# Three out products begun in advance of the last modes, z pairs in other steps, and weight loads in another order

## The diff under test

Three products ("pre") sum the first 8 of 12 channel blocks of out products 0, 1 and 2 in steps 2, 2 and 3, and the out products later add the last four and the earlier state. They wait for the first two groups of modes by a semaphore of their own. The second z pair goes from step 5 to step 1, the third from step 13 to step 18. The spreading of B and C and the loads of the pooled values come before weight load 3 of the slot in place of load 2.

```diff
+PRE_STEP = [2, 2, 3]
+PRE = 2 * MT
-Z_STEP = [n for n in (0, 5, 13, GN_STEP + 1, LN_STEP, IN_STEP[-1] + 1) for _ in range(2)]
+Z_STEP = [n for n in (0, 1, 18, GN_STEP + 1, LN_STEP, IN_STEP[-1] + 1) for _ in range(2)]
...
             if here:
                 todo += [("z", m) for m in on(n, Z_STEP)]
+            if back and here:
+                todo += [("pre", j) for j in on(n, PRE_STEP)]
             if back:
                 todo += [("out", j) for j in on(n, BACK_STEP)]
...
-                    if n == 2 and t.here is not None:
-                        spread(t.s, t.h)
                     if n == 2 and t.back is not None:
                         load_s(h, 0)
                         load_s(h, 1)
-                    if n == 2 and t.here is not None and t.front is not None:
+                    if n == WR and t.here is not None:
+                        spread(t.s, t.h)
+                    if n == WR and t.here is not None and t.front is not None:
                         load_pr(t, s, h, 0)
                         load_pr(t, s, h, 1)
...
-            def product(t, e, ksteps, lhs, rhs, plus=None):
+            def product(t, e, ksteps, lhs, rhs, plus=None, begun=0):
                 k, uses = t.bank(*e)
-                pe.wait_ge(mm_free[k], FREE + uses)
-                for n in range(ksteps):
+                if not begun:
+                    pe.wait_ge(mm_free[k], FREE + uses)
+                for n in range(begun, ksteps):
...
+                if kind == "pre":
+                    if i == 0:
+                        pe.wait_ge(yhat_part, (GROUPS - 1) * s)
+                    w = weights(t, "out", i)
+                    k, uses = t.bank("out", i)
+                    pe.wait_ge(mm_free[k], FREE + uses)
+                    for n in range(PRE):
+                        pe.matmul(mm_ps[:, k, 0:TOK], w[:, n * P:(n + 1) * P], us[:, hf, n * TOK:(n + 1) * TOK],
+                                  start=(n == 0), stop=False)
...
-                to_modes(dve, o, along_y(tmp, MT * HB), along_y(uv, MT * HB), yhat_ready if g == GROUPS - 1 else None)
+                to_modes(dve, o, along_y(tmp, MT * HB), along_y(uv, MT * HB), yhat_ready if g == GROUPS - 1 else yhat_part)
```

More of the change, by code:

```diff
@@ L142 @@
 SIZES_LAG = 2
-Z_STEP = [n for n in (0, 5, 13, GN_STEP + 1, LN_STEP, IN_STEP[-1] + 1) for _ in range(2)]
+Z_STEP = [n for n in (0, 1, 18, GN_STEP + 1, LN_STEP, IN_STEP[-1] + 1) for _ in range(2)]
 assert DT_STEP[0] < STEPS - 2
-assert all((m - NZ) * NQ + 7 <= n <= m * NQ + 2 for m, n in enumerate(Z_STEP))
+assert all((m < NZ or (m - NZ) * NQ + 7 <= n) and n <= m * NQ + 2 for m, n in enumerate(Z_STEP))
 def on(n, steps):
@@ L176, in __init__ @@
         every = [e for todo in self.steps for e in todo]
-        self.product = {e: i for i, e in enumerate(e for e in every if e[0] != "xp")}
+        self.product = {e: i for i, e in enumerate(e for e in every if e[0] not in ("xp", "pre"))}
         self.chunks, self.at = [], []
@@ L185, in __init__ @@
                     self.at += [n] * len(begun)
-                elif kind in ("out", "xp"):
+                elif kind == "pre":
+                    self.chunks.append(("out", i, ("out", i)))
+                    self.at.append(n)
+                elif kind == "xp" or kind == "out" and ("out", i) not in [c[:2] for c in self.chunks]:
                     self.chunks.append((kind, i, (kind, i)))
@@ L598, in layers @@
     skips = sem("skips")
-    yhat_ready = sem("yhat_ready")
+    yhat_ready, yhat_part = sem("yhat_ready"), sem("yhat_part")
     cgrp_sum, cgrp_read = sem("cgrp_sum"), sem("cgrp_read")
@@ L922, in state_before @@
                         return chunk4(lds[:, c % 2, :])[:, :, i % JC, :]
-                    product(t, e, KI, lambda n: w[:, n * P:(n + 1) * P], lambda n: us[:, hf, n * TOK:(n + 1) * TOK], state_before)
+                    product(t, e, KI, lambda n: w[:, n * P:(n + 1) * P], lambda n: us[:, hf, n * TOK:(n + 1) * TOK], state_before,
+                            PRE if t.here is not None and i < len(PRE_STEP) else 0)
                 if kind == "pe":
@@ L1325, in run @@
                                 step_sizes(s, h, g)
-            per = 7 + 4 + 2 + 7 + 1 + KI + KI + 8 * (KI // MT) - 1
+            per = 7 + 4 + 2 + 7 + 1 + KI + KI + 7 * (KI // MT)
             each_slot(run, lambda a, b: o.loop(a, b, HALVES * per))
```

## The computation

```python
x = x + _L0_conv_ref(_gn(x), ...)      # and L1, L2, L3 alike; _gn: group norm, 32 groups
# one layer:
xp = x.reshape(B, C, 3, H // 3, 3, W // 3).mean(axis=(3, 5))       # 9 tokens an image
tok = xp.reshape(B, C, 9).transpose(0, 2, 1) @ pe_w + pe_b
h = (tok - mu) / jnp.sqrt(var + LN_EPS) * ln_g + ln_b
xs, z = split(h @ in_w)                                            # 1536 channels each
xc = silu(conv1d(xs, conv_w, 3 taps, per channel) + conv_b)
dbc = xc @ xproj_w                                                 # step rank 48, B 16, C 16
delta = softplus(dbc[:, :48] @ dtproj_w + dtproj_b)
s = exp(delta * A) * s + delta * B * xc                            # recurrence over the tokens
y = (s * C).sum(states) + xc * D_param
out = (y * silu(z)) @ out_w                                        # back to 2048 channels
out = bilinear resize of out from 3 x 3 to 24 x 12
```

## Baseline

| what | value |
|---|---|
| median time of 3 runs | 4439.25 us (4436.82 to 4441.06) |
| profiled execution | 4446.52 us, span 4444.8 us |
| PE busy | 3111.0 us, 70% |
| DVE busy | 3348.8 us, 75% |
| ACT busy | 1574.4 us, 35% |
| POOL busy | 1915.9 us, 43% |
| mean granted TensorE clock | 0.806 of full speed |

### One profiled run, no edit

One profiled execution on the slowest core, in us unless ns is written; L12 is line 12 of the kernel. 1 busy time (PEld: TensorE's weight loads), 2 busy tenths in 40 slices (PEclk: granted clock), 3 DMA queues, 4 the chain that ended last, 5 costly groups with the idle time before them and its releaser, 6 DMA issues. The chain is left out here.

```text
span 4444.8 us, 41912 instructions
## 1 busy us (share of the span) xinstructions
PE 3111.0 (70%) x12866; PEld 2258.6 (51%) x12866; DVE 3348.8 (75%) x3164; ACT 1574.4 (35%) x2921; POOL 1915.9 (43%) x1134
## 2 busy tenths in 40 slices
PE   7767765664868869879869779769759167555564
PEld 5545554443646647657647557547637144223232
DVE  6999999249886886886886886886887924565564
ACT  5545543045444345444344444444434400000000
POOL 0000000028686676677677677677667830000000
PEclk9888887776989989989889889879879577555555
DMA  7455452443568568468469469458547337999999
GB/s 305 181 237 214 184 242 121 129 140 89 137 189 225 134 179 229 130 192 231 125 180 242 128 180 245 128 170 239 132 141 207 85 103 286 423 423 423 423 423 397
DMA packets 246093, 954.51 MB, mean 215 GB/s; under 512 B 15552, under 2 KB 85696, under 8 KB 237712
## 3 DMA queue, kind: packets, MB, share of 16 engines
q1 hardware_dynamic: 175264, 649.95, 40.0%
q0 software_dynamic: 36848, 151.38, 17.0%
q10 hardware_dynamic: 33792, 151.00, 8.2%
HBM read 635.83 MB, written 184.32 MB: 185 GB/s over the span
## 5 line engine op out<-in xcount | busy, mean ns | idle before, releaser
L1295 DVE TENSOR_TENSOR_SCAN st<-dA,work_ps 128x1152 f32<-128x1152 f32 x384 | 980.8, 2554 | 234.9 <-ACT dA L1095 110.2
L899 PE MATMUL mm_ps<-us,wring 128*128 128x288 f32 x3072 | 784.9, 413 | 331.8 <-DVE us L296 322.2
L818 POOL TENSOR_TENSOR st<-st,bc 128x1152 f32<-128x1152 f32 x288 | 784.2, 2723 | 360.5 <-DVE st L1295 360.5
L1095 ACT ACTIVATE dA<-xr,neg_a 128x256 f32<-128x256 f32 x1536 | 652.6, 500 | 665.6 <-DVE st L1295 617.5
L899 PEld LDWEIGHTS mm_ps<-us,wring 128*128 128x128 f32 x3072 | 592.6, 194 | 506.1 <-DVE us L296 226.7
L899 PE MATMUL mm_ps<-hid,wring 128*128 128x288 f32 x2304 | 631.0, 437 | 140.0 <-DVE us L1247 63.4
L401 PE MATMUL sums<-xb,st_con 128*128 128x288 f32 x2048 | 531.9, 425 | 207.8 <-DMA xb<-x_dram 207.8
L899 PEld LDWEIGHTS mm_ps<-hid,wring 128*128 128x128 f32 x2304 | 474.2, 207 | 294.5 <-issue 124.4
L401 PEld LDWEIGHTS sums<-xb,st_con 128*128 128x128 f32 x2048 | 407.9, 200 | 331.4 <-issue 214.1
L1486 DVE TENSOR_TENSOR xa<-xa,acc 128x1152 f32<-128x1152 f32 x256 | 336.6, 1351 | 273.0 <-DMA xa<-x_dram 258.8
L1440 PE MATMUL acc<-ap_spread,turned 9*128 9x288 f32 x2048 | 323.5, 737 | 299.7 <-DVE xa L1486 275.8
(11 more groups left out here) (164 smaller groups left out, 3971.7 us busy)
## 6 DMA issues: line engine op xcount, KB each, us to landing
xb<-x_dram SPq DMA_DIRECT2D x64, 2304.0 KB, 14.2
xa<-x_dram SPq DMA_DIRECT2D x64, 2304.0 KB, 49.3
out_dram<-xa ACTq DMA_DIRECT2D x64, 2304.0 KB, 31.1
wring<-outw_dram SPq DMA_DIRECT2D x128, 768.0 KB, 5.9
wring<-inp_dram SPq DMA_DIRECT2D x96, 768.0 KB, 5.0
xr<-st POOLq DMA_DIRECT2D x96, 576.0 KB, 5.7
wring<-pe_dram SPq DMA_DIRECT2D x64, 768.0 KB, 5.2
odd<-st POOLq DMA_DIRECT2D x80, 576.0 KB, 5.1
```

What stands on the lines that cost most here:

```text
L818: pool.tensor_tensor(to, v, bc[:, STATE + q * NS:STATE + (q + 1) * NS, :], ALU.mult).then_inc(weighted, 1)
L899: ins = pe.matmul(mm_ps[:, k, 0:TOK], lhs(n), rhs(n), start=(n == 0), stop=(not plus and n == ksteps - 1))
L1095: ins = act.activation(v, d, func, bias=bias, scale=neg_a[:, h, a:a + 1])
L1295: dve.tensor_tensor_scan(st[:, n % NST, :], dA[:, n % NDA, :], drive_ps, 0.0, ALU.mult, ALU.add).then_inc(scanned, 1)
```

## Forecast, written ahead of the run

TensorE was taken as the limit in middle slots from the last modes to the third group of dt products. That chain summed to about 0; 3 us in each of seven slots, 21 us, gave 4420 us, range 4385 to 4455.

## On the chip

The kernel needs nearly the same time, 0.43% more.

| what | before | after |
|---|---|---|
| median time of five runs | 4439.25 us (4436.79 to 4443.16) | 4458.78 us (4447.68 to 4472.65) |
| ratio | | 1.0043, 95% interval 1.0025 to 1.0061 |
| profiled execution | 4446.52 us, span 4444.8 us | 4447.68 us, span 4445.9 us |
| PE busy | 3111.0 us, 70% | 3104.9 us, 70% |
| DVE busy | 3348.8 us, 75% | 3365.9 us, 76% |

The change makes the kernel 19.5 us, or 0.43%, slower. The two traces must be read with care here: the profiled execution of after is the fastest of its five, and the one of before is slower than any of its five timed ones. So the traces differ by 1 us where the medians differ by 19.5 us. They show which waits are there; the size of the effect is taken from the medians.

What follows compares the result with a forecast made beforehand.

Steps and rivals of the forecast that it cites:

- the advance blocks do not run in idle time: Middle slots: the early blocks wait for VectorE's read of z 0 and start at about 1632.6 us, 4.2 us later than the outs.
- the chain to the dt products: TensorE, last modes to third group of dt products: +4.2 us start, -6.0 us z pair, +1.5 us late weights, about 0.
- what remains: Last outs end 6 us earlier, z wait at step 15 goes, scans 18 and 19 come earlier: 3 us in each of seven slots.
- the ring of three weight buffers: Out product 3 gets weights only when out product 0 finishes, 5 us before; a load takes 5.9 us, about 1 to 2 us lost.
- the z pair at step 18: Dt products 10 and 11 take its banks; if that and the ring cost 3 us net a slot, about 4460 us; slower 0.20.
- the weights ahead of the spreading cost nothing: In steps 0 to 4, weights loaded ahead of the spreading cost nothing, since the spreading waits for GpSimd anyway.

## Afterwards

### Why the prediction was wrong

The forecast was 4420 us, faster, with a range of 4385 to 4455; the kernel took 4458.78 us against 4439.25 us, a ratio of 1.0043 (1.0025 to 1.0061). The outcome has two parts. What the change was to win was not won, because its first out product waits for a PSUM bank: with that bank read one step earlier the kernel took 4402.01 us. And the third advance product makes it slower than before, as it leaves the ring no time to fetch the weights of out product 3: with two in place of three the kernel took 4445.08 us (1.0007).

**Right: the advance blocks do not run in idle time.** The prediction read from the bank order that the first out product takes the bank of the first z product, which VectorE reads only after the last modes and step 2. The trace after shows it in every slot: TensorE waits 193.3 us for that read, seven times. When VectorE read the first two z pairs a step earlier, with all else as changed, the ratio was 0.9915, 57 us less than the change. That wait, which the change itself made by putting four z products ahead of the first out product, is why nothing is gained. It mainly takes back what the moved z pair brings: with the earlier read and no advance products at all the kernel took 4407.92 us (0.9929).

**Right in its sum, in part by luck: the chain to the dt products stays as long.** The sum was 4.2 us of later start, less 6.0 us for the z pair moved ahead, plus 1.5 us for late weights. From the begin of the last modes to the end of the third group of dt products it was 138.1 us before and 138.2 us after, in a middle slot. The start is 4.3 us later and the z pair gives back 5.8 us, as foretold. But in that slot out product 3 has no late weights. In place of the 1.5 us stand 1.1 us of slower matmuls at the start and 0.5 us more of wait for the weights of a later out product. The 1.1 us: from the first matmul behind the idle time to out product 3 it is 22.0 us, and before, without the z pair that stood between, 20.9 us. The granted clock is 0.50 at first in both (from 1636.4 to 1640.0 us, before from 1628.4 to 1632.0 us), then 0.76 over 5 us after the change, and 0.97 over 4.2 us before. Over the seven slots the third group of dt products starts 0.7 us later after the modes than before, on average.

**Wrong, and the step that failed: what remains was put at 3 us won in each of seven slots, 21 us.** The reason was that scans 18 and 19 come earlier and with them the transfer that a scan behind the dt products waited 3.84 us for. That wait is indeed gone in the middle slot, but behind it stood another that ends no earlier. The group norm waits for sums that TensorE can only make when ScalarE has squared a chunk, and ScalarE comes to that after the softplus behind the dt products. So it hangs on the dt products, which come no earlier: the group norm begins 16.3 us after their end before and 16.4 us after the change, 154.4 us and 154.6 us after the modes. TensorE waits 8.26 us for the squared chunk, and VectorE 2.97 us behind that, where it waited 0.74 us before. A wait that goes was counted as won without asking what ends next. Over the whole kernel the runs show the same: with only two advance products, where the ring costs nothing that can be seen, the ratio is 1.0007 (0.9998 to 1.0016), which leaves no room for 21 us (0.47%). That the group norm is the reason in every slot is read from one slot and not shown: in the profiled execution, the fastest of five, the six stretches between the last modes of neighbouring slots are together 10.4 us shorter than before, and 11.5 us are lost outside them.

**Right in kind, and near in size: the ring of three weight buffers.** The prediction gave it 1 to 2 us a slot, 7 to 14 us in all, and set it off against gains in a sum of about zero. With those gains not won, it is the main cause of the slowdown. With three products begun and none finished, all three buffers are held, and the weights of out product 3 can be fetched only when out product 0 is done, 4.9 us before they are needed (3337.99, the end of out product 0, to 3342.84, the end of out product 2), while the median landing of such a load is 6.2 us. Without advance products the kernel took 4447.44 us (ratio 1.0009, 1.0000 to 1.0019); with two of the three it took 4445.08 us (1.0007, 0.9998 to 1.0016), and the weights have 8.7 us. With two the cost can no longer be seen, so it is not paid by each advance product but by the third one, which leaves no whole product to cover the load. The change's ratio of 1.0043 less these is about 0.35%, some 15 us; by the medians it is 11 to 14 us. The traces say the same of the place: in the four kernels with three advance products out product 3 waits for its weights in 12 of 28 slots, in the four with two or none in none of 28. Another cost of the third product, or a ring of four buffers, was not tried.

Where the load comes late by 1.96 us, out product 3 also takes 7.78 us in place of 5.98 us, partly at the lower granted clock, so this late load costs 3.8 us and not 2. With the spreading put back, whose time equals the change's (ratio 1.0044), the trace had waits before out product 3 in four of seven slots, 5.6 us together and some 9 us with the slow matmuls; the profiled execution of the change had two, 3.3 us together. Not all of the 11 to 15 us are seen in a trace: the rest is argued from the run with two.

The Trainium skill, in the page "TensorE: Matmul & The Clock Gate", section "HAM oscillation — how this bites in real kernels", tells of a kernel whose waits for transfers between products throttle the clock, so that the next product starts slow. The trace here agrees for this wait: 1.96 us, then 7.78 us for 5.98 us at a mean granted clock of 0.81. It does not after every one: in the trace of before, none of six such waits was followed by slow matmuls.

**Open: the z pair at step 18.** The way to the slower side that the prediction named joined the ring and the banks of this pair, at about 4460 us. The time came out there, but mostly by the ring. In the middle slot VectorE waits 6.09 and 2.46 us for this pair, yet the dt products that take its banks need 2.20 us, as before. With the pair back in step 13 and all else changed the kernel took 4453.84 us (ratio 1.0024, 1.0014 to 1.0033), perhaps 5 to 8 us less than the change, with overlapping intervals. As this kernel has three advance products too, part of what the third one costs may hang on where this pair stands.

**Right as far as the runs can tell: the weights ahead of the spreading cost nothing.** With the old order the kernel took 4460.13 us (ratio 1.0044, 1.0027 to 1.0061).

### What to carry to other kernels

Where products rotate through banks in the order of the program, moving one product moves the bank of every later one: before work is put into idle time, follow the bank it will be given to the instruction that frees it. Here one read on VectorE, moved one step ahead into time in which it waited anyway, turned a ratio of 1.0043 into 0.9915. Work that is begun early holds its inputs longer: count how many ring buffers are held by begun products, and leave one whole product between the release of a buffer and the need for what is loaded into it. And when a wait is to go, name the wait that ends next, and take the difference to it as the gain.

### What the runs showed of the hardware

What a late weight load costs TensorE is often more than the wait, and the wait's length does not settle it. In the trace of before, six waits of 0.84 to 2.50 us for weights before an out product were each followed by 6.09 us for its 24 matmuls. After waits of 3.46 and 4.16 us (the change) and of 3.50 and 5.59 us (without advance products) the same 24 took 7.77, 7.63, 7.78 and 8.55 us. Between these lengths it can be either: 2.23 us (the pair back in step 13) and 3.20 us (the spreading put back) were followed by 6.09 us, and 1.96 us (the change), 2.08 us (without advance products) and 2.53 us (the early read) by 7.77 or 7.78 us. The nearest pair is 1.95 us, followed by 6.09 us before, and 1.96 us, followed by 7.78 us in the change. So two executions of one kernel whose loads land a microsecond apart can differ by more than that. Whether this is why the five times of the change spread over 25 us is not shown; those of the kernel before spread over 6 us in its five and over 11 us in 19 later runs.
